# One order of steps per engine in a transformer block with fp32-split matmuls

## The chip, the cores and the metric

One Trainium2 chip, 8 cores, each running the same program on its own two of the sixteen batches; no core talks to another. The metric is the device time of the slowest core, in microseconds. Engines: TensorE (PE), VectorE (DVE), ScalarE (ACT), GpSimd (POOL), and SyncE (SP), which here only issues DMAs.

## The reference

Per batch of 256 tokens with 256 channels:

```
sa, ca, ga, sb, cb, gb = split(silu(c) @ wmod, 6)
ga, gb = sign(ga) * max(|ga|, 0.25), the same for gb
h = layernorm(x) * (1 + ca) + sa
q, k, v = h @ (codes * scales) + bias        # 16 heads of 128, scales per 32 rows
attn = softmax(q k^T / sqrt(128)) v          # per head
x = x + ga * (attn @ (codes * scales) + bo)
h = layernorm(x) * (1 + cb) + sb
f = relu(h @ ternary(W_fc).T) ** 2           # 1024 hidden, ternary over groups of 64
x = x + gb * (rms_norm(f) @ ternary(W_proj).T)
```

## The kernel before, in words

Nearly every operand of a large matmul is kept as two halves, a rounded one (fp32r, "hi") and the rest ("lo"), and each product is three matmuls: hi by hi, hi by lo, lo by hi. Each half costs an instruction: ACT writes the hi half (a copy out of PSUM or SBUF), then DVE subtracts it from the source and writes the lo half.

The weights of q, k, v and o come in 32 blocks of 512 KB (codes and scales, two heads each; `BLOCKS`). SP loads a block into one of four staging tiles (`w_stage`, `NST = 4`; a block may be loaded when the lo half of the block four before it has been written), POOL multiplies codes by scales (L437; block 0 on DVE, L662), ACT writes the hi half (L513), DVE the lo half (L643). A job is one projection product: q or k of one head for both batches (6 matmuls of 512 columns, L873) or v of two heads for one batch (12 of 256 columns, L885), into one of two PSUM banks (`a_ps`, `b_ps`) in turn; its split follows (L550 and L693, for v L542 and L699). The next job into a bank waits for the DVE half of the split.

A unit is one head of one batch, 32 in all; the last twelve are six heads of batch 0, then six of batch 1. Each unit runs: scores on PE (L912, 6 matmuls), maxima on DVE (L736), exp on ACT (L559), reciprocal on DVE (L741), normalisation on POOL (L451), 4 transposes on PE (L921), split of the probabilities (L565, L744), values on PE (L933), split of the values (L570, L749), output projection on PE (L947), added up in `y_ps`.

The start: x, c and the first third of `wmod` are loaded, PE runs 25 matmuls of zeros (L824), then the modulation (L830), four transposes per batch of the normalised x (L842); the modulated `h1` is written in fp32 (L525, L671), its hi half from that (L528), its lo half from both (L676). Then q and k of head 0, from whole blocks.

The gates `ga` and `gb` are computed as rows on two partitions (a job of L894's kind), signed on DVE (L721 to L730, `gate_signs`), stored to DRAM, and loaded back onto all 128 partitions; POOL then adds the gated output bias to x (`x1_seed`, L497). The ternary weights take 8 tiles, each through ACT, one PE matmul, DVE (L711, L714) and POOL (L459, L465).

The tail, per batch: gate and residual on DVE (L765, L773), statistics (L626, L629, L631), power on POOL (L470), normalisation on DVE (L637, two instructions), transposes (L961), `h2` in fp32, its hi and lo halves (L589, L782, L592, L786). The feed-forward runs in pieces of two hidden chunks (the last two of batch 1 are single): matmuls (L977), relu on ACT (L601), square on DVE (L793; piece 0's on ACT, L605), hi half on ACT (L610), lo half (L476 on POOL for pieces 0 to 2, else L798 on DVE), fourth power on ACT (L616) added up on POOL (L482, L486) and by PE (L1003), projection (L989). The last steps gate, scale and store (L809, L815).

All of this is ordered by one list, `PLAN_TABLE`. Each engine's program walks the same list and does its own part of each step:

```
for step, n in PLAN:
    if step == "scores":
...
    elif step == "weights" and n + LEAD < len(BLOCKS):
        product(n + LEAD)
```

So the halves of one split stand at one place of the list on ACT and on DVE, and POOL's product of a block stands two blocks ahead of its split.

## Time and profile before

| | |
|---|---|
| three runs, median | 211.09 us (210.34 to 226.24) |
| profiled execution, its own time | 211.22 us |
| span of its slowest core (core 3) | 209.4 us |
| spans of all eight cores | 206.1 to 209.4 us |
| PE busy in the span | 193.0 us, 92% |
| DVE, ACT, POOL busy | 169.2, 136.4, 119.5 us |
| moved by DMA | 22.57 MB |

The profile follows one execution on its slowest core. Busy is time with an instruction in flight; the span runs from the first instruction to the last and the run's own time is 1.8 us longer. Ends of matmuls are modelled, so a group of matmuls is best measured by the start of the next. "L873" is line 873 of the kernel before.

### The profile page before, as it was taken

What the parts mean: (1) busy time and instruction counts of PE and PEld (TensorE: products, weight loads), DVE (VectorE), ACT (ScalarE), POOL (GpSimd) and SP (SyncE); (2) the same over time, 40 slices, a digit from 0 to 9 for tenths busy, and PEclk for the clock granted to TensorE, in tenths of its full rate; (3) what the DMA queues carried; (4) which work ended last, traced back from release to release, by engine and by line L of the source; (5) the groups of instructions that cost most, each with busy time, mean ns of one, the idle gap of its engine ahead of it and who ended that gap; (6) DMA issues with size and microseconds to landing.
All of it is one profiled execution on the core that took longest, in us unless ns stands there. A gap on an engine that the chain in (4) does not pass through costs nothing.

```text
span 209.4 us, 4003 instructions; the slowest of 8 cores (206.1 to 209.4 us)
## 1 busy us (share of the span) xinstructions
PE 193.0 (92%) x1341; PEld 175.3 (84%) x1341; DVE 169.2 (81%) x301; ACT 136.4 (65%) x327; POOL 119.5 (57%) x108
## 2 busy tenths in 40 slices
PE   7594998999999999999999999999999999996992
PEld 5483897789899889898989789987999988985981
DVE  3479569899987998968899978888678799488594
ACT  2074177777775757885788589656757876774750
POOL 2246257755914958986767685593713144083781
PEclk9969699999999999999999999999999999997895
DMA  4865994459464250551074523600000000000002
GB/s 114 277 232 182 246 278 139 144 147 293 166 205 150 100 197 8 152 142 61 0 211 117 227 100 105 200 0 0 3 0 0 3 2 2 3 0 0 0 3 100
DMA packets 7627, 22.57 MB, mean 108 GB/s; under 512 B 1076, under 2 KB 1590, under 8 KB 7608
## 3 DMA queue, kind: packets, MB, share of 16 engines
q1 hardware_dynamic: 7608, 22.32, 34.6%
q8 instruction: 11, 0.18, 0.3%
q14 instruction: 8, 0.07, 0.1%
HBM read 21.79 MB, written 0.53 MB: 107 GB/s over the span
## 4 chain that ended last, share of the span: by engine, by line
PE 62%; DVE 20%; ACT 5%; issue 5%; DMA 3%; POOL 2%; SPq 1%; DVEq 0%; ACTq 0%; POOLq 0%
PE a_ps L873 10%; PE o_ps L933 8%; PE b_ps L873 8%; PE s_ps L912 7%; PE y_ps L947 7%; PE t_ps L921 5%; PE b_ps L885 4%; PE a_ps L885 4%; DMA wmod<-wmod 3%; DVE wk_lo L643 3%; DVE pT_lo L744 2%; DVE qT_lo L693 2%; DVE wq_lo L643 2%; PE y_ps L989 2%; PE a_ps L977 1%
## 5 line engine op out<-in xcount | busy, mean ns | idle before, releaser
L451 POOL TENSOR_TENSOR prob<-prob,row_inv 128x512 f32<-128x512 f32 x32 | 36.6, 1144 | 41.0 <-DVE row_inv L741 41.0
L437 POOL TENSOR_TENSOR w_stage<-w_stage 128x512 f32<-128x512 f32 x31 | 43.5, 1412 | 18.0 <-DMA w_stage<-wv_blocks 8.0
L559 ACT ACTIVATE prob<-s_ps,neg_max 128x256 f32<-128x256 f32 x64 | 29.7, 471 | 7.0 <-DVE neg_max L736 4.8
L565 ACT ACTIVATE pT_hi<-t_ps 128x512 fp32r<-128x512 f32 x32 | 19.1, 598 | 11.2 <-PE t_ps L921 11.2
L744 DVE TENSOR_TENSOR pT_lo<-t_ps,pT_hi 128x512 fp32r<-128x512 f32 x32 | 21.8, 680 | 5.5 <-ACT pT_hi L565 5.5
L736 DVE TENSOR_REDUCE neg_max<-s_ps 128x2 f32<-128x512 f32 x32 | 21.7, 680 | 2.4 <-PE s_ps L912 2.4
L921 PE MATMUL t_ps<-ident,prob 128*128 128x128 f32 x128 | 19.4, 274 | 1.0 <-DVE pT_lo L744 0.7
L749 DVE SCALAR_TENSOR_TENSOR oT_lo<-o_ps,bias,oT_hi 128x256 fp32r<-128x256 f32 x32 | 15.2, 474 | 5.7 <-ACT oT_hi L570 5.7
L570 ACT ACTIVATE oT_hi<-o_ps,bias 128x256 fp32r<-128x256 f32 x32 | 15.2, 474 | 6.3 <-PE o_ps L933 5.5
L912 PE MATMUL s_ps<-kT_hi,qT_hi 128*128 128x256 f32 x64 | 19.1, 299 | 0.0
L912 PE MATMUL s_ps<-kT_lo,qT_hi 128*128 128x256 f32 x64 | 18.1, 283 | 0.0
L912 PE MATMUL s_ps<-kT_hi,qT_lo 128*128 128x256 f32 x64 | 18.1, 282 | 0.0
L921 PEld LDWEIGHTS t_ps<-ident,prob 128*128 128x128 f32 x128 | 14.7, 140 | 2.7 <-issue 1.5
L933 PE MATMUL o_ps<-pT_hi,v_hi 128*128 128x256 f32 x64 | 13.9, 299 | 0.0
L459 POOL TENSOR_TENSOR tern_mask<-tern_mask,tern_scale 128x512 bf16<-128x512 bf16 x8 | 9.7, 1218 | 6.7 <-DVE tern_mask L714 6.7
L947 PE MATMUL y_ps<-wo_hi,oT_hi 128*128 128x256 f32 x64 | 13.5, 292 | 0.0
L947 PE MATMUL y_ps<-wo_lo,oT_hi 128*128 128x256 f32 x64 | 12.9, 283 | 0.0
L933 PE MATMUL o_ps<-pT_lo,v_hi 128*128 128x256 f32 x64 | 12.9, 283 | 0.0
L933 PE MATMUL o_ps<-pT_hi,v_lo 128*128 128x256 f32 x64 | 12.9, 282 | 0.0
L947 PE MATMUL y_ps<-wo_hi,oT_lo 128*128 128x256 f32 x64 | 12.9, 282 | 0.0
L559 ACT ACTIVATION_READ_ACCUMULATOR prob<-s_ps,neg_max 128x1 f32 x64 | 12.8, 200 | 0.0
L912 PEld LDWEIGHTS s_ps<-kT_lo,qT_hi 128*128 128x128 f32 x64 | 12.4, 193 | 0.3
(184 smaller groups left out, 564.4 us busy)
## 6 DMA issues: line engine op xcount, KB each, us to landing
w_stage<-wq_blocks SPq DMA_DIRECT2D x8, 512.0 KB, 3.6
w_stage<-wk_blocks SPq DMA_DIRECT2D x8, 512.0 KB, 4.1
w_stage<-wv_blocks SPq DMA_DIRECT2D x8, 512.0 KB, 4.3
w_stage<-wo_blocks SPq DMA_DIRECT2D x8, 512.0 KB, 4.5
wmod<-wmod SPq DMA_DIRECT2D x1, 1024.0 KB, 8.3
tern<-w_fc SPq DMA_DIRECT2D x4, 256.0 KB, 6.6
tern<-w_proj SPq DMA_DIRECT2D x4, 256.0 KB, 3.6
gates<-gates_dram SPq DMA_DIRECT2D x1, 768.0 KB, 4.0
```

The costliest lines, as they stand in the source:

```text
L437: pool.tensor_tensor(w_stage[b][:, 0:GW], w_stage[b][:, 0:GW], w_stage[b][:, GW:2 * GW], ALU.mult).then_inc(w_prod, 1)
L451: pool.tensor_tensor(prob[:, n % 2, :, :], prob[:, n % 2, :, :], row_inv[:, n % 2, :].unsqueeze(2).to_broadcast([P, QC, S]), ALU.mult).the ...
L559: e = act.activation(prob[:, n % 2, q, :], s_ps[n % 2][:, q * S:(q + 1) * S], ACT.Exp, bias=neg_max[:, n % 2, q:q + 1], accum_out=row_sum[ ...
L565: act.activation(pT[HI][:, n % 2, :], t_ps[:, :], ACT.Copy).then_inc(pT_hi, 1)
L736: dve.tensor_reduce(neg_max[:, n % 2, :], s_ps[n % 2][:, :].rearrange("p (q k) -> p q k", q=QC), AX.X, ALU.max, negate=True).then_inc(max_ ...
L744: dve.tensor_tensor(pT[LO][:, n % 2, :], t_ps[:, :], pT[HI][:, n % 2, :].bitcast(F32), ALU.subtract).then_inc(pT_lo, 1)
L873: mm = pe.matmul(ps[:, cols], weight(kind, of_w, h)[:, d, :], hT[of_h][:, d, cols], start=i == 0 and d == 0 and cols.start == 0, stop=i == ...
L885: mm = pe.matmul(ps[:, t * VG * HD:(t + 1) * VG * HD], hT[of_h][:, d, tokens], w["v"][of_w][pair % NRING["v"]][:, d * VG * HD:(d + 1) * VG ...
L912: mm = pe.matmul(s_ps[n % 2][:, q * S:(q + 1) * S], qT[a][:, qk_place(batch, h), q * P:(q + 1) * P], kT[b][:, qk_place(batch, h), :], star ...
L921: mm = pe.transpose(t_ps[:, k * S + q * P:k * S + (q + 1) * P], prob[:, n % 2, q, k * P:(k + 1) * P], ident[:, :])
L933: mm = pe.matmul(o_ps[:, 0:S], v[of_v][:, v_place(h // VG, batch).start + k, h % VG * HD:(h % VG + 1) * HD], pT[of_p][:, n % 2, k * S:(k + ...
L947: mm = pe.matmul(y_ps[batch][:, t * D:(t + 1) * D], oT[of_o][:, n % 2, t * P:(t + 1) * P], weight("o", of_w, h), start=h == 0 and t == 0 a ...
```

## The change

- The single list becomes five, one per engine (`PE_PLAN`, `ACT_PLAN`, `DVE_PLAN`, `POOL_PLAN`, `SP_PLAN`). The two halves of a split, the product of a block, its load and its use can each stand anywhere in their engine's list. Order of jobs and units changes too.
- First heads: blocks q 0 and k 0 are loaded, multiplied and split in halves of one head (four of 256 KB, `HALVES`); the products of the first two halves move to DVE. q and k of head 0 are made per batch (`Jka`, `Jqa`), batch 0 ahead of batch 1's transposes. `wmod` is two DRAM tensors; its first part is issued ahead of x of batch 1. c and the biases are loaded from ACT's queue.
- The hi half of `h1` and `h2` is written straight from PSUM (`Ha`, `Hb`, `Gha`, `Ghb`) with the fp32 form beside it (`Hc`, `Hd`, `Gfa`, `Gfb`).
- Gates: made as columns with the rest of the modulation (`Jm`, 16 matmuls of 2 columns), signed on 128 partitions in small instructions (`Gs`), spread by PE as transposes of a broadcast column (`Jg`, `Js`, 12 in all), copied by ACT (`Lg`); the gated bias is added to x by DVE (`Sd`). No DRAM round trip.
- Feed-forward: relu goes to its own tile `ra`; ACT squares that into the hi half (`Ra`) while DVE squares from PSUM (`Qd`). All lo halves are on DVE (`Rd`). Hi and lo parts of both matmul steps stand apart in PE's list. `sq` and `r` have 4 buffers for 3, and batch 1's pieces have five PSUM banks. Batch 1's projection has a bank for each half of the tokens, and the last steps run per half (`Zm`, `Zf`).

```
-LEAD = 2
+WARM_UP, WARM_HOLD = 25, 6
+NRA, NSQ, NR = 3, 4, 4
...
+HALVES = 4
+BLOCKS = [("q", 0, 0), ("k", 0, 0), ("q", 0, 1), ("k", 0, 1)] + [(m, g, None) for m, g in FULL[2:]]
...
-PLAN_TABLE = """
-    Jq0 Jk0 Lq0 w3 Lk0 Jk1
-    S0 Lk1 Jq1 M0
-    S1 Lq1 Jv0 E0 M1
-    S2 N0 w4 E1 Jq2 M2 N1 Lv0 T0
...
+PE_PLAN = """
+    Md.0 Tx.0 Kw.6 Jka.0 Jqa.0 Tx.1 Jv.0 S.0 Jk.1 Jka.1 Jqa.1 Jk.3 Jq.2 S.1 T.0 Jq.1 Jq.3 V.0 S.2 S.3 Jk.2 Jv.5
+    T.1 O.0 Jv.1 Jq.5 T.2 S.4 S.5 Jk.6 T.3 V.1 Jv.2 O.1 V.2 Jv.3 S.6 Jk.4 O.2 Jq.6 Jv.4 V.3 Jq.4 Jk.5 T.4 S.7
+    Jq.8 Jt.0 V.4 T.5 S.8 O.3 O.4 S.9 V.5 T.6 Jq.10 Jk.7 T.7 V.6 O.5 S.10 S.11 V.7 T.8 O.6 O.7 V.8 T.9 S.12 O.8
...
+    T.23 Jv.14 S.25 S.26 T.24 V.23 Jv.11 S.27 O.21 T.25 O.22 O.23 V.24 T.26 S.28 O.24 V.25 S.29 T.27 Jv.13 V.26
+    O.25 T.28 O.26 V.27 S.30 T.29 S.31 Jv.15 V.28 O.27 T.30 Tn.0 V.29 O.28 T.31 Fh.0 V.30 Fl.0 O.29 O.30 V.31
+    Ph.0 Pl.0 O.31 Fh.1 Fh.2 Fl.1 Fl.2 Ph.1 Fh.3 Fl.3 Tn.1 Ph.2 Pl.1 Pl.2 Ph.3 Fh.4 Fh.5 Pl.3 Fl.4 Fl.5 Fh.6
+    Fl.6 Fh.7 Fl.7 Fh.8 Ph.4 Fl.8 Ph.5 Pl.4 Pl.5 Ph.6 I.0 Pl.6 Ph.7 Ph.8 Pl.7 Pl.8 I.1 I.2 I.3
 """
-
-
...
+DVE_PLAN = """
+    Cs.0 Sx.0 Bq.0 Ax.0 Wu.0 Wu.1 Wl.0 Mc.0 Sx.1 Hb.0 Wl.1 Hd.0 Wl.2 Hl.0 Ax.1 Wl.3 Lkal.0 Hb.1 Wl.4 Lqal.0 Hd.1
+    Wl.5 Hl.1 M.0 Wl.6 Lvl.0 R.0 Lkl.1 Wl.7 Lqal.1 Lkal.1 Wl.8 Lkl.3 M.1 Lql.2 pl.0 R.1 Lql.1 Wl.10 Lql.3 ol.0
+    M.2 M.3 Wl.11 R.2 Wl.12 Lkl.2 Wl.9 Lvl.5 pl.1 R.3 Wl.14 Lvl.1 Lql.5 pl.2 M.4 Wl.15 Wl.16 M.5 R.4 Lkl.6 ol.1
...
+    M.27 Lvl.11 ol.23 pl.25 R.27 ol.24 pl.26 M.28 M.29 R.28 ol.25 pl.27 R.29 Lvl.13 ol.26 Ga.0 Gr.0 pl.28 Gt.0
+    M.30 ol.27 M.31 Gx.0 R.30 pl.29 R.31 Lvl.15 ol.28 Ghb.0 pl.30 Gfb.0 ol.29 Gl.0 pl.31 ol.30 Qd.0 Rd.0 ol.31
+    Ga.1 Gr.1 Gt.1 Qd.1 Qd.2 Gx.1 Rd.1 Rd.2 Ghb.1 Qd.3 Gfb.1 Rd.3 Gl.1 Zm.0 Zm.1 Qd.4 Qd.5 Rd.4 Rd.5 Qd.6 Rd.6
+    Qd.7 K.0 Qd.8 Rd.7 Rd.8 Zm.2 Zm.3 Zf.0 Zf.1 K.1 Zf.2 Zf.3
+"""
+POOL_PLAN = """
...
+POOL_PLAN = """
+    Px.0 Wu.2 Px.1 Wu.3 Wu.4 Wu.5 Wu.6 Wu.7 Wu.8 N.0 Wu.10 N.1 Wu.11 Wu.12 Wu.9 N.2 Wu.14 N.3 Wu.15 Wu.16 Wu.13
+    Wu.18 N.4 N.5 Wu.19 Wu.20 Wu.22 Wu.17 Wu.23 Wu.24 N.6 Wu.21 Wu.27 Tv.0 N.7 Wu.26 N.8 Wu.25 N.9 Wu.28 N.10
...
+SP_PLAN = """
+    Dx.0 Dm.0 Dw.0 Dw.1 Dx.1 Dw.2 Dw.3 Dw.4 Dw.5 Dw.6 Dw.7 Dw.8 Dm.1 Dw.9 Dw.10 Dw.11 Dw.12 Dw.14 Dt.0 Dt.1
+    Dw.15 Dw.16 Dw.13 Dw.18 Dt.2 Dt.3 Dw.19 Dw.20 Dw.22 Dw.17 Dw.23 Dw.24 Dw.21 Dw.27 Dw.26 Dw.25 Dw.28 Dw.30
+    Dw.32 Dw.31 Dt.4 Dt.5 Dw.29 Dw.33 Dt.6 Dt.7 Do.0 Do.1 Do.2 Do.3
...
+                elif step == "Dw":
+                    m, g, _ = BLOCKS[n]
+                    f = FULL_AT[m, g]
+                    if f >= NST:
+                        sp.wait_ge(w_lo, max(W_LO["Wl", i] for i in blocks_of(*FULL[f - NST])))
+                    sp.dma_start(w_stage[f % NST][:, :, :, :], blocks[m][g]).then_inc(w_in[f % NST], 16)
...
-                elif step == "gate_store":
-
-                    sp.wait_ge(gates_set, 5)
-                    sp.dma_start(gates_dram, gate_rows[:, :, :]).then_inc(gates_stored, 16)
-                elif step == "gate_load":
-                    sp.wait_ge(gates_stored, 16)
-                    sp.dma_start(gates[:, :, :, :].rearrange("p b k n -> p (b k n)"),
-                                 gates_dram.rearrange("b k n -> (b k n)").unsqueeze(0).to_broadcast(
...
-                elif step == "relu2_split" and n in LO_ON_POOL:
-                    count = PIECES[n][2]
-                    pool.wait_ge(r_hi, n + 1)
-                    wait(pool, r_lo, n)
-                    pool.tensor_tensor(r[LO][n % NR][:, 0:count, :], sq[n % NSQ][:, 0:count, :],
-                                       r[HI][n % NR][:, 0:count, :].bitcast(F32), ALU.subtract).then_inc(r_lo, 1)
...
+                if step == "Ha":
+                    act.wait_ge(mod1_set, 1)
+                    act.wait_ge(h1T_ready, DC * n + 1)
+                    act.activation(hT[HI][:, 0, n * S:(n + 1) * S], ln1_ps[n][0][:, 0:S], ACT.Identity,
+                                   scale=mod1[:, 1, 0, n:n + 1], bias=mod1[:, 0, 0, n:n + 1]).then_inc(h1_hi_act, 1)
+                elif step == "Hc":
+                    act.wait_ge(h1T_ready, DC * n + 1)
+                    act.activation(h1[:, 0, n * S:(n + 1) * S], ln1_ps[n][0][:, 0:S], ACT.Identity,
+                                   scale=mod1[:, 1, 0, n:n + 1], bias=mod1[:, 0, 0, n:n + 1]).then_inc(h1_f32_act, 1)
...
+                elif step == "Lg":
+                    act.wait_ge(job_ready, JOB["Jg", n])
+                    act.activation(gates[:, n, :, :], job_bank("Jg", n)[:, :].rearrange("p (k n) -> p k n", k=2),
+                                   ACT.Copy).then_inc(gates_copied, 1)
...
+                elif step == "Ra":
                     count = PIECES[n][2]
-                    act.wait_ge(sq_done, n + 1)
-                    wait(act, proj_done, n - NR + 1)
-                    act.activation(r[HI][n % NR][:, 0:count, :], sq[n % NSQ][:, 0:count, :], ACT.Copy).then_inc(r_hi, 1)
...
-            def gate_signs():
-
-                g = gate_rows[:, 0:2, :]
-                dve.wait_ge(job_lo, JOB_AT["gates", 0] + 1)
-                dve.tensor_scalar(sign[:, :, :], g, 0.0, 2.0, ALU.is_ge, ALU.mult).then_inc(gates_set, 1)
-                dve.wait_ge(gates_set, 1)
-                dve.tensor_scalar(sign[:, :, :], sign[:, :, :], -1.0, None, ALU.add).then_inc(gates_set, 1)
-                dve.wait_ge(gates_set, 2)
-                dve.tensor_tensor(g, g, sign[:, :, :], ALU.mult).then_inc(gates_set, 1)
-                dve.wait_ge(gates_set, 3)
-                dve.scalar_tensor_tensor(g, g, 0.25, sign[:, :, :], ALU.max, ALU.mult).then_inc(gates_set, 1)
-                dve.wait_ge(gates_set, 4)
-                dve.wait_ge(bo_in, 16)
-                dve.tensor_tensor(gate_rows[:, 2, :], gate_rows[:, 0, :], bo_row[:, :], ALU.mult).then_inc(gates_set, 1)
...
+                elif step == "Gs":
+
+                    raw = mod2[:, 0:4:3, :, :]
+                    dve.wait_ge(job_lo, PART_LO["Lm", 0])
+
+                    dve.tensor_scalar(gate_sign[:, :, :, :], raw, 0.0, -0.5, ALU.is_ge, ALU.add).then_inc(gates_set, 1)
+                    dve.wait_ge(gates_set, 1)
+                    dve.scalar_tensor_tensor(gate_mag[:, :, :, :], raw, 4.0, gate_sign[:, :, :, :],
+                                             ALU.mult, ALU.mult).then_inc(gates_set, 1)
+                    dve.wait_ge(gates_set, 2)
+                    dve.scalar_tensor_tensor(gate_cols[:, :, :, :], gate_mag[:, :, :, :], 0.5, gate_sign[:, :, :, :],
+                                             ALU.max, ALU.mult).then_inc(gates_set, 1)
+                    dve.wait_ge(gates_set, 3)
+                    dve.wait_ge(bias_in, 16)
+                    dve.tensor_tensor(gate_bo[:, :, :], gate_cols[:, 0, :, :],
+                                      bias[:, 3 * H:3 * H + DC].unsqueeze(2).to_broadcast([P, DC, B]),
...
+                elif step == "Sd":
+
+                    dve.wait_ge(job_ready, JOB["Js", 0])
+                    dve.wait_ge(xn1_ready, TC)
+                    for b in range(B):
+                        own_x1 = x1[:, b * QC:(b + 1) * QC, :]
+                        seed = job_bank("Js", 0)[:, b * D:(b + 1) * D].unsqueeze(1).to_broadcast([P, QC, D])
+                        add = dve.tensor_tensor(own_x1, own_x1, seed, ALU.add)
+                        add.then_inc(x1_seeded if b == 0 else job_lo, 1)
...
+                elif step == "Qd":
+
+                    count = PIECES[n][2]
                     dve.wait_ge(relu_done, n + 1)
-                    wait(dve, sq_done, n)
-                    dve.scalar_tensor_tensor(place, fc_out(n), 0.0, place, ALU.max, ALU.mult).then_inc(sq_done, 1)
-                elif step == "relu2_split" and n not in LO_ON_POOL:
+                    wait(dve, p4_done, n - NSQ + 1)
...
+                elif step == "Zm":
+
+                    b, t = n // QC, n % QC
+                    dve.wait_ge(proj_done, PROJ_COUNT[LAST_PIECE[b]] - (QC - 1 - t if b else 0))
+                    dve.tensor_tensor(xn2[b][:, t, :], proj_out(b, t), gates[:, b, 1, :], ALU.mult).then_inc(z_gated, 1)
+                elif step == "Zf":
+                    b, t = n // QC, n % QC
+                    dve.wait_ge(rms_rstd, b + 1)
                     dve.wait_ge(z_gated, n + 1)
-                    for t in range(n * QC, (n + 1) * QC):
-                        dve.scalar_tensor_tensor(x1[:, t, :], xn2[n][:, t % QC, :], rstd[:, 2, t:t + 1], x1[:, t, :],
...
+            def broadcast(ps, columns):
+
+                for i, column in enumerate(columns):
+                    mm = pe.transpose(ps[:, i * P:(i + 1) * P], column.to_broadcast([P, P]), ident[:, :])
+                return mm
...
+                elif step == "Jm":
+                    free_bank((step, n))
                     pe.wait_ge(wmod2_in, 16)
-                    for i, first in enumerate((0, 3 * D)):
```

## Rows read from the trace of the kernel before

**Rows 1.** Spans and mean granted TensorE clock of two of the cores

```profile
core 3: 209.4 us, clock 0.965
core 6: 206.1 us, clock 0.979
```

**Rows 2.** Stages: length, PE, PEld, DVE, ACT, POOL busy, clock, DMA share, GB/s

```profile
0.00:30.00 30.00, 23.49 (x128) 19.39 (x129) 18.85 (x40) 11.98 (x25) 11.10 (x20) 0.89 0.76 220
30.00:170.00 140.00, 137.66 (x974) 125.83 (x974) 120.52 (x205) 101.78 (x253) 89.61 (x72) 1.00 0.35 110
...
184.00:209.40 25.40, 18.30 (x134) 17.16 (x132) 18.67 (x33) 12.84 (x26) 14.91 (x13) 0.85 0.06 21
```

**Rows 3.** Timeline of the start: start us, duration, engine, line, tiles, idle before

```profile
8.95 2.16 PE L830 MATMUL t_ps<-cT,wmod 128*128 128x2 f32 x16 [2.38 <-DMA wmod<-wmod]
...
10.83 0.69 DVE L662 TENSOR_TENSOR w_stage<-w_stage 128x512 f32<-128x512 f32 x1 [2.92 <-DMA w_stage<-wq_blocks]
...
12.33 1.28 POOL L437 TENSOR_TENSOR w_stage<-w_stage 128x512 f32<-128x512 f32 x1 [5.19 <-DMA w_stage<-wk_blocks]
...
12.76 0.63 ACT L528 ACTIVATE hT_hi<-h 128x512 fp32r<-128x512 f32 x1
...
16.39 1.77 DVE L643 SCALAR_TENSOR_TENSOR wk_lo<-w_stage,wk_hi 128x512 fp32r<-128x512 f32 x1
```

**Rows 4.** The chain that ended last, in order of time: start us, us, what

```profile
21.04 2.93 PE a_ps L873 x6
23.97 0.83 PE s_ps L912 x6
...
30.44 0.45 PE t_ps L921 x4
...
40.65 1.82 PE b_ps L894 x8
...
62.38 1.68 PE a_ps L830 x16
```

**Rows 5.** Stages as in rows 2, 30 to 40 us and 50 to 60 us

```profile
30.00:40.00 10.00, 9.42 (x64) 8.30 (x64) 8.36 (x13) 6.54 (x18) 7.43 (x7) 1.00 0.61 186
...
50.00:60.00 10.00, 9.52 (x68) 8.56 (x67) 9.68 (x16) 6.59 (x15) 8.13 (x7) 1.00 0.58 188
```

**Rows 6.** DVE's timeline at the gates

```profile
49.30 1.67 DVE L727 SCALAR_TENSOR_TENSOR gate_rows<-gate_rows,sign 2x512 f32<-2x512 f32 x1
51.00 1.15 DVE L730 TENSOR_TENSOR gate_rows<-gate_rows,bo_row 2x256 f32<-2x256 f32 x1
```

**Rows 7.** Timeline of the tail

```profile
175.53 1.24 DVE L637 TENSOR_SCALAR xn<-x,mv,rstd 128x256 f32<-128x256 f32 x2
...
183.74 0.40 PE L947 MATMUL y_ps<-wo_hi,oT_lo 128*128 128x256 f32 x2
183.93 3.01 POOL L476 TENSOR_TENSOR r_lo<-sq,r_hi 128x512 fp32r<-128x512 f32 x2 [7.64 <-ACT r_hi L610]
...
187.72 1.26 POOL L482 TENSOR_TENSOR p_sum<-p_sum,p 128x512 f32<-128x512 f32 x1
187.80 2.61 DVE L637 TENSOR_SCALAR xn<-x,mv,rstd 128x256 f32<-128x256 f32 x2 [0.19 <-POOL rstd L470]
...
190.46 0.66 PE L961 MATMUL s_ps<-ident,xn 128*128 128x128 f32 x4 [2.49 <-DVE xn L637]
...
206.17 0.88 DVE L815 SCALAR_TENSOR_TENSOR x<-xn,rstd,x 128x256 f32<-128x256 f32 x2
```

**Rows 8.** DMA issues of the first 60 us: KB each, median us from issue to landing

```profile
w_stage<-wq_blocks SPq DMA_DIRECT2D x5, 512.0 KB, 8.0
w_stage<-wk_blocks SPq DMA_DIRECT2D x5, 512.0 KB, 4.1
```

**Rows 9.** Lo halves of the weights: line, tiles, count | busy us, mean ns | idle before

```profile
L643 DVE SCALAR_TENSOR_TENSOR wk_lo<-w_stage,wk_hi 128x512 fp32r<-128x512 f32 x8 | 10.7, 1332 | 0.0
...
L643 DVE SCALAR_TENSOR_TENSOR wo_lo<-w_stage,wo_hi 128x512 fp32r<-128x512 f32 x8 | 6.9, 864 | 0.9 <-ACT wo_hi L513 0.9
```

More of the change, by code:

```diff
@@ L220, in build_adaln_block @@
         oT = both("oT", [P, 2, S])
[L221 removed]
         x1 = own("x1", [P, TC, D], F32)
[L223 removed]
+        gates = own("gates", [P, B, 2, D], F32)
         w1_at = top[0]
```

948 lines of the change are left out of this document (492 added, 456 removed).

## The prediction, made before the result was known

> **What bounds the kernel now.** I read the cores first. All eight do the same work, and the slowest, core 3, shows the lowest of the two clocks printed and 3.3 us more than core 6 [rows 1]: a few microseconds hang on TensorE's clock, not on work. Then the busy time by stage [rows 2]. From 30 to 170 us PE is busy 137.7 of 140 us: PE's own instructions bound this stage, and reordering can win at most the 2.3 us of idle there, plus what hides inside jobs (below). The two ends are different: to 30 us PE is busy 23.5 us, much of it zeros and half-clock matmuls (mean clock 0.89), and from 184 us on 18.3 of 25.4 us at 0.85. So the ends hold what can be won.
>
> The start is a chain through the load of `wmod`, for which PE waits 2.38 us, the modulation and the weights [rows 3]; the first scores start at 23.97 us and the first transposes of probabilities at 30.44 us [rows 4]. After 30 us DVE is nearly as full as PE: 9.68 of 10 us between 50 and 60 us [rows 5]. That is what the change must get past.
>
> The sums below go from the profiled execution, 211.2 us with a span of 209.4. It lies 0.1 us above the median of the runs, so the same differences hold for the median.
>
> **Start: half blocks, and hi halves straight from PSUM.** `wmod` had 0.5 MB of x ahead of it and now has 0.25 MB. Block q 0 landed at 10.83 us, block k 0 at 12.33 us [rows 3]: 1.5 to 2.0 us per 0.5 MB. So `wmod` comes 0.8 to 1.0 us earlier, the modulation starts at about 8.0 us and ends at 10.1 us. The hi half no longer waits for a fp32 copy, which saves the 0.63 us step [rows 3], but DVE has batch 1's statistics ahead of `Hb.0`, and x of batch 1 now comes behind wmod and two half blocks: 1.25 MB before it, so about 10.8 us, and the first product starts near 12.7 us. From there DVE sets the pace. Before the first scores it has 3 half-size lo halves, `Hd`, two `Hl`, batch 1's normalisation, the first block v and two splits of head 0: I add them up one after the other (0.4 for a half-size one, 0.7 for a full one, taken from the 0.69 us product of the full block [rows 3]) and come to 18.7 us for `S.0`, against 23.97 us [rows 4].
>
> The first transposes wait for POOL. `N.0` stands behind the product of block o 0 (`Wu.8`), whose load waits until the lo half of v 0 is written, at about 17.7 us; landing takes 4.1 us, as block k's median [rows 8], the product 1.28 us [rows 3], the normalisation about as long: `T.0` at 24.5 us. It stood at 30.44 us, and PE has by then done one unit's scores (0.7 us) less than before: **5.2 us gained**. The ends: with a landing of 8.0 us, as block q's median [rows 8], `T.0` comes at 28.5 us and 1.2 us are left; if the loads run closer together than before, 6 us. I take 5.2 because in this stretch only one load is on its way at a time, as for the k blocks.
>
> **What is late next.** Behind `T.0` PE has 6.3 us of work up to `Jv.5`, at 30.9 us. That job needs block v 2, the twelfth piece in the queue: 7.2 MB moved by then, behind the 1 MB rest of wmod. The core moved 6.6 MB (220 GB/s) in the first 30 us [rows 2], with gaps. Without gaps it lands at 29 to 30 us, and product and split add 2.5 us. PE waits 0.5 to 2 us; I take 1.0. It replaces the 0.6 us of idle in the same stretch of the kernel before [rows 5]. **Net +0.4 us.**
>
> **Gates.** Removed: five DVE instructions on two partitions, 1.67 and 1.15 us for the last two [rows 6], about 4.4 us of DVE with the copy out of PSUM; two DMAs; two POOL additions. They stood where PE lost 0.5 us of 10 [rows 5], which I give back: −0.5 us. The gate product of 1.82 us [rows 4] goes; the modulation job doubles from 1.7 us [rows 4] to 3.4: −0.1 us. Added on PE: 12 transposes at 0.11 us, a quarter of the 0.45 us of a unit's four [rows 4]: +1.35 us, in a stage where PE is the bound, so all of it counts. Small DVE instructions (`Lm`, `Gs`), two additions of 0.7 us (`Sd`) and two ACT copies lie beside PE work: nothing, as long as their bank is not wanted within about 1 us. **Net +0.75 us.** Loads on ACT's queue cost two issues while ACT has nothing else to do: c's chain ends long before `wmod` lands.
>
> **Order in the middle.** The lists take a split's DVE half away from where its ACT half stands. The gain has the 2.3 us of idle less what is counted already as its end, plus stalls within jobs; the loss is open. Between +3 and −3 us, I take zero: DVE's load from 30 us on stays what it was (4.4 us less for the gates, against 1.4 for `Sd` and the extra `h2` forms).
>
> **Tail.** From the end of batch 0's and 1's last output projection (183.74 us) to the end there are 25.4 us. `Ga`, `Gr`, statistics, power and `Gx` follow; `Gx` took 2.61 us here and 1.24 us for batch 0 [rows 7]. In that stretch POOL ran adds and lo halves at 1.26 and 1.5 us each; the change leaves POOL only the adds. I give `Gx` 1.3 us, or 2.0 if an add meets it: `Tn.1` comes at 5.8 to 6.5 us behind the last projection, not 6.7 [rows 7]. Then the list has one projection piece (0.96 us: 8 matmuls at 0.12) done earlier than before. Against that, lo halves of pieces 0 to 2 go to DVE, 2 us in all, some of it ahead of `Ghb.1`; and at the very end both halves of batch 0 are finished ahead of batch 1's mean square, which costs about 0.8 us (two such instructions took 0.88 us [rows 7]). Piece by piece I come to 22.1 us to the last write where it was 23.1: **−1.0 us**, between 0 and −2.8. The separate square (`Ra` beside `Qd`) takes 0.7 us off the way to a hi half, which ACT, with 15 feed-forward instructions in the last 12 us, mostly eats. Shorter waits keep the clock up at least in part: **−0.5 us**, of the 3.3 us by which cores differ [rows 1]; it could be 0 or 2.
>
> **Sum:** −5.2 + 0.4 + 0.75 + 0 − 1.0 − 0.5 = −5.55, so 211.2 − 5.6 = 205.6 and for the median **205.5 us**.
>
> **A rule against it.** `Gx` doubles while POOL runs; the lo half of a weight block takes 1.77 us right beside POOL's products, where a product of the same size took 0.69 us with POOL idle [rows 3]. The Trainium skill, page "SBUF — State Buffer", section "Who interferes with whom", says that a DVE instruction with two SBUF inputs contends with a GpSimd instruction that reads SBUF, and that the later one blocks until the first is done. The trace agrees, by the 2.61 us of `Gx` as well. The change has more such DVE instructions (two half products, three lo halves) and lets POOL's products stand anywhere; the rule alone would make the second rival below.
>
> **The rivals.**
>
> *The start's gain is given back (209 us).* DVE is at 9.68 of 10 us [rows 5]. If PE starts its main stage 5 us earlier, DVE must do 30 to 60 us' work with less idle time to draw on: its idle of 11 us in the first 30 [rows 2] has to be used in full. If half of it stays idle because loads come too late, PE waits 3 to 4 us between 25 and 60 us: 205.5 + 3.5 = 209. For it: the fill of DVE. Against: the gate steps leave exactly that stretch.
>
> *DVE is locked out by POOL (216 us).* If lo halves of weights take 1.77 us throughout instead of about 1.0 on average (the means of the four kinds lie between 0.86 and 1.33 us [rows 9]), the first 17 blocks cost 13 us more DVE time, of which 4.4 (gates) and 2.3 (idle) are covered: 6.5 us late, and 3 to 4 us more over the other blocks, where DVE has 19 us idle in 140 [rows 2]. 205.5 + 10 = 215.5 to 216. It decides from a mean of about 1.6 us per block. Against: POOL's total work shrinks.
>
> *The separate orders pay in the middle and the clock stays up (202 us).* Taking 2 of the 2.3 us of idle, and 1.5 us more at the tail: 205.5 − 3.5.
>
> *The change doesn't do what it says:* half blocks are no help if `wmod` and x of batch 1 set the first product anyway. Then `S.0` comes at about 21 us and the result is that of the first rival.
>
> **How the numbers follow.** Forecast (203 to 207.5 us) 0.45; start given back, or no help (207.5 to 211) 0.27; better middle (up to 203) 0.18; locked out or another order fault (above 211) 0.10. A measurement of this kernel tells 2%, 4.2 us, from no change: faster means under 206.9. That is 0.18 and nearly nine tenths of the forecast's 0.45: 0.57. Slower (over 215.3) 0.09, between them 0.34. The range, 201 to 210.5 us, takes the forecast, most of the better case and most of the given-back start.
>
> **What would show it.** `S.0` before 20 us and `T.0` before 26 us show the start; PE idle near `Jv.5` the load. PE idle from 30 to 170 us of 1 to 3 us says the middle held; over 5 us says the first rival. The mean of the lo-half instruction: 1.0 us, or 1.6 for the lock. `Gx.1` at 1.3 us, and 22 us from the last output projection to the last write, show the tail. Wrong altogether if the slowest core's clock falls again behind a new wait.

## The result, and the profile of the changed kernel

The change made the kernel slower. Its runs took 222.24, 222.32, 223.44 and 234.99 us, those of the kernel before beside them, on the same chip, 210.34, 211.09, 212.19 and 226.24 us. In some executions, whatever the kernel, the cores of one die show a lower granted clock and the time is some per cent longer, as in the last one of each kernel here; ratios compare only the others. The ratio is 1.054, 95% interval 1.045 to 1.063. 205.5 us was forecast, 201 to 210.5 the range. The profiled execution took 222.3 us, its slowest core's span is 220.5.

The page of cores, which answers to [rows 1], shows it first:

```profile
core 4: 220.5 us, clock 0.921
...
core 7: 211.2 us, clock 0.968
```

The cores now lie 9.3 us apart instead of 3.3, and the clock of the slowest went from 0.965 to 0.921. So the change seems to have made the time hang on something in which equal programs differ. The stages of core 4, in the columns of [rows 2] and [rows 5]:

```profile
0.00:30.00 30.00, 22.61 (x110) 19.20 (x111) 18.91 (x43) 10.92 (x24) 10.89 (x20) 0.72 0.65 181
...
30.00:170.00 140.00, 135.11 (x917) 123.36 (x916) 115.06 (x197) 97.50 (x239) 85.03 (x69) 0.96 0.34 113
194.00:220.50 26.50, 18.93 (x138) 17.90 (x136) 19.51 (x38) 12.56 (x26) 12.16 (x10) 0.86 0.06 20
```

To 30 us PE did 110 matmuls, not 128, at a mean clock of 0.72 for 0.89. From 30 to 170 us its idle time grew from 2.3 to 4.9 us, and its clock fell below 1.00, which it never did before.

**Where the time went.** Busy time hides a matmul that runs at half clock, so I counted work instead: matmuls started by a time, at undisturbed prices (0.23 us for 512 columns, 0.12 for 256, 0.11 for 128 or 2), taken from that time. The matmuls of zeros count as no work. What is left is time without work, in us:

| by | core 3 before | core 4 changed | median of eight before | of eight changed |
|---|---|---|---|---|
| 30 us | 17.0 | 19.3 | 15.9 | 17.2 |
| 90 us | 20.4 | 27.4 | 18.7 | 23.8 |
| 110 us | 20.9 | 30.8 | 19.7 | 27.6 |
| 180 us | 23.0 | 31.7 | 21.9 | 28.5 |

Between the two slowest cores 2.3 us were lost by 30 us, 4.7 more by 90 and 2.9 in the gate stage; 1.2 came back by 180, and 0.6 went again by the end of the last output projection. The gates' added matmuls (16 of two columns, 12 transposes) are 3.1 us of work on top, less the 1.8 us of the gate product that is gone. The tail lost 0.6. These come to about the 11.1 us between the two spans.

**The start.** Timeline of core 4, answering to [rows 3] and [rows 4]:

```profile
9.43 3.54 PE L838 MATMUL t_ps<-cT,wmod 128*128 128x2 f32 x16 [3.66 <-DMA wmod<-wmod]
16.16 5.10 POOL L461 TENSOR_TENSOR w_stage<-w_stage 128x256 f32<-128x256 f32 x4
16.35 1.21 DVE L666 TENSOR_TENSOR hT_lo<-h,hT_hi 128x512 fp32r<-128x512 f32 x1
17.48 2.66 DVE L629 TENSOR_SCALAR xn<-x,mv,rstd 128x256 f32<-128x256 f32 x2
20.06 1.49 DVE L674 SCALAR_TENSOR_TENSOR wk_lo<-w_stage,wk_hi 128x256 fp32r<-128x256 f32 x1
24.73 0.41 PE L958 MATMUL s_ps<-kT_hi,qT_hi 128*128 128x256 f32 x1
32.41 0.60 PE L969 MATMUL t_ps<-ident,prob 128*128 128x128 f32 x4
```

The first scores come at 24.73 us and the first transposes at 32.41, where 18.7 and 24.5 were forecast. On the eight cores the first scores lie at 21.4 to 24.7 us (before: 22.3 to 23.8) and the first transposes at 28.4 to 32.4 (before: 28.7 to 30.3). While POOL works through four products (one of a half block, three of whole ones), DVE's normalisation takes 2.66 us, and a half-size lo half 1.49 for the 0.41 it takes alone. Between first scores and first transposes PE is idle for only 0.16 us. The modulation starts at 9.43 us here, 7.75 to 9.68 on the eight cores, where it was 8.35 to 9.61: on three of them `wmod` came no earlier than before.

**The loads.** SP's queue on the same core (each row is an issue):

```profile
16.45 0.33 SPq L420 DMA_DIRECT2D w_stage<-wk_blocks  x1
21.57 0.33 SPq L420 DMA_DIRECT2D w_stage<-wv_blocks  x1
...
23.39 0.43 SPq L411 DMA_DIRECT2D wmod<-wmod  x1
```

A staging tile is free when the lo half of everything in it is written, and with half blocks that is the second half's, the 20.06 us row above. So block k 1 goes out at 16.45 us, behind the second lo half of q 0, and block v 1 at 21.57, behind that of k 0 (in the kernel before block k 0's lo half ended at 18.16 us). This is read from the trace; no run has whole first blocks and all else as here. The DMA engines stood nearly still ahead of it, and then everything came at once:

```profile
20.00:24.00 4.00, 3.23 (x14) 2.72 (x14) 4.00 (x8) 2.01 (x4) 1.26 (x1) 0.50 0.04 6
24.00:28.00 4.00, 4.00 (x25) 3.73 (x24) 3.00 (x6) 2.49 (x7) 0.36 (x1) 0.84 1.01 289
```

The chain that ended last runs through that crowd (start, us, what):

```profile
27.21 9.14 DMA w_stage<-wk_blocks
...
38.71 4.60 POOL w_stage L461 x3
```

**The gates.** PE's timeline, where there were rows of gates and a job of 16 before:

```profile
97.27 3.98 PE L838 MATMUL b_ps<-cT,wmod 128*128 128x2 f32 x32
...
102.96 1.05 PE L874 MATMUL a_ps<-hT_hi,wk_lo 128*128 128x512 f32 x2
104.19 1.09 PE L881 MATMUL b_ps<-ident,gate_cols 128*128 128x128 f32 x4 [0.17 <-DVE gate_cols L714]
```

```profile
98.00:100.00 2.00, 2.00 (x20) 2.00 (x20) 0.67 (x2) 0.00 (x0) 0.00 (x0) 1.00 0.21 35
100.00:102.00 2.00, 2.00 (x11) 1.90 (x11) 0.68 (x4) 0.00 (x0) 0.58 (x1) 0.60 0.63 227
102.00:104.00 2.00, 2.00 (x5) 1.00 (x4) 1.93 (x3) 0.63 (x1) 1.81 (x2) 0.50 0.00 0
```

Behind the 32 two-column matmuls the granted clock falls to 0.50, the lower level (1.2 GHz), with no idle time of PE before it. The next job's pairs take 1.05 us, not 0.62 as at full clock. This happens on six of the eight cores. The Trainium skill, page "TensorE: Matmul & The Clock Gate", section "What's actually happening", says that the gate goes by how busy PE has been; what the profile counts as busy can't be that measure here, since it is 2.00 of 2.00 in each of these slices.

On cores 6 and 7 the clock stays at 1.00 behind the same 32 matmuls, yet the columns are spread little sooner. Core 7:

```profile
90.34 3.63 PE L838 MATMUL b_ps<-cT,wmod 128*128 128x2 f32 x32
...
94.35 0.99 DVE L709 TENSOR_SCALAR gate_sign<-mod 128x8 f32<-128x8 f32 x1
95.28 1.26 POOL L461 TENSOR_TENSOR w_stage<-w_stage 128x512 f32<-128x512 f32 x1
95.38 1.18 DVE L711 SCALAR_TENSOR_TENSOR gate_mag<-mod,gate_sign 128x8 f32<-128x8 f32 x1
96.60 0.17 DVE L714 SCALAR_TENSOR_TENSOR gate_cols<-gate_mag,gate_sign 128x8 f32<-128x8 f32 x1
96.91 0.62 PE L881 MATMUL b_ps<-ident,gate_cols 128*128 128x128 f32 x4 [1.44 <-DVE gate_cols L714]
```

```profile
94.00:96.00 2.00, 1.47 (x6) 0.86 (x6) 1.92 (x5) 0.59 (x2) 1.85 (x2) 1.00 0.10 39
```

Two of the three small sign steps run beside a POOL product and take 0.99 and 1.18 us, the third, of the same size, 0.17. From the modulation to the spread it is 6.57 us here, and 6.56 to 7.59 on the cores where the clock falls. So here DVE's signs set that stretch; where PE is slower it waits less for them (0.17 us on core 4). What the clock costs shows behind it. Unit 14's transposes, on core 7 and on core 4:

```profile
115.45 0.60 PE L969 MATMUL t_ps<-ident,prob 128*128 128x128 f32 x4
124.16 0.60 PE L969 MATMUL t_ps<-ident,prob 128*128 128x128 f32 x4
```

From the start of the modulation to them cores 6 and 7 take 25.1 us and the six others 26.9 to 27.4; the fall costs 1.8 to 2.3 us.

**The tail**, answering to [rows 7]:

```profile
198.42 0.73 DVE L629 TENSOR_SCALAR xn<-x,mv,rstd 128x256 f32<-128x256 f32 x2
198.84 5.77 POOL L481 TENSOR_TENSOR p_sum<-p_sum,p 128x512 f32<-128x512 f32 x3 [0.76 <-ACT p L607]
201.78 1.71 DVE L807 TENSOR_TENSOR r_lo<-sq,r_hi 128x512 fp32r<-128x512 f32 x1
203.41 1.76 DVE L793 TENSOR_TENSOR h2T_lo<-h,h2T_hi 128x512 fp32r<-128x512 f32 x1
205.22 0.74 PE L1033 MATMUL a_ps<-h2T_lo,w1T 128*128 128x256 f32 x4 [0.94 <-DVE h2T_lo L793]
```

Batch 1's normalisation fell from 2.61 to 0.73 us, more than forecast. Then POOL's three additions (1.9 us each; one took 1.26 in [rows 7]) meet DVE's lo halves, which take 1.71 and 1.76 us, and PE waits for both, 0.71 us for the first and 0.94 for the second. From the end of the last output projection (194.65 us) to the end there are 25.85 us. Measured the same way there were 25.26 before (from 184.14 us; 183.74 in the prediction is the start of that row).

### The profile page after: what moved, and what is told of

The parts are those of the page before. It is cut to its first block, busy times and chain, and to the rows that moved or that the text cites. A ratio compares the mean times of both kernels' runs of the same rounds, so it can differ in the third digit from the quotient of the medians.

```text
span 220.5 us, 4121 instructions; the slowest of 8 cores (211.2 to 220.5 us)
## 1 busy us (share of the span) xinstructions
PE 200.5 (91%) x1359; PEld 183.9 (83%) x1359; DVE 172.8 (78%) x318; ACT 137.6 (62%) x331; POOL 114.2 (52%) x104
## 4 chain that ended last, share of the span: by engine, by line
PE 40%; DVE 21%; POOL 13%; DMA 12%; issue 7%; ACT 4%; DVEq 0%; POOLq 0%; SPq 0%; ACTq 0%
DMA w_stage<-wk_blocks 7%; PE o_ps L983 6%; PE y_ps L997 5%; PE b_ps L874 5%; PE s_ps L958 5%; POOL w_stage L461 5%; PE a_ps L923 5%; DMA wmod<-wmod 4%; PE t_ps L969 4%; DVE wk_lo L674 3%; PE a_ps L874 3%; POOL prob L464 3%; DMA w_stage<-wv_blocks 2%; PE b_ps L838 2%; DVE xn L629 2%
## 5 line engine op out<-in xcount | busy, mean ns | idle before, releaser
L461 POOL TENSOR_TENSOR w_stage<-w_stage 128x512 f32<-128x512 f32 (+1 forms) x32 | 44.1, 1391 | 22.9 <-DMA w_stage<-wk_blocks 8.2
L464 POOL TENSOR_TENSOR prob<-prob,row_inv 128x512 f32<-128x512 f32 x32 | 35.8, 1124 | 30.8 <-DVE row_inv L749 30.5
L752 DVE TENSOR_TENSOR pT_lo<-t_ps,pT_hi 128x512 fp32r<-128x512 f32 x32 | 21.9, 684 | 3.2 <-ACT pT_hi L564 3.0
L744 DVE TENSOR_REDUCE neg_max<-s_ps 128x2 f32<-128x512 f32 x32 | 21.4, 680 | 2.3 <-PE s_ps L958 2.3
L969 PE MATMUL t_ps<-ident,prob 128*128 128x128 f32 x128 | 20.2, 282 | 0.5 <-DVE pT_lo L752 0.3
L969 PEld LDWEIGHTS t_ps<-ident,prob 128*128 128x128 f32 x128 | 15.6, 146 | 1.7 <-issue 0.5
L450 POOL TENSOR_TENSOR rstd<-veps,neg_half 128x2 f32<-128x2 f32 x6 | 4.5, 754 | 22.8 <-DVE veps L623 21.2
L997 PE MATMUL y_ps<-wo_hi,oT_hi 128*128 128x256 f32 x64 | 14.3, 306 | 0.0
L997 PE MATMUL y_ps<-wo_hi,oT_lo 128*128 128x256 f32 x64 | 13.6, 295 | 0.6 <-DVE oT_lo L757 0.6
L958 PEld LDWEIGHTS s_ps<-kT_hi,qT_hi 128*128 128x128 f32 x64 | 12.4, 194 | 1.4 <-issue 0.7
```

The lines of the kernel that those rows point to most:

```text
L461: pool.tensor_tensor(stage(n, 0), stage(n, 0), stage(n, 1), ALU.mult).then_inc(prod_pool, 1)
L464: pool.tensor_tensor(prob[:, n % 2, :, :], prob[:, n % 2, :, :], row_inv[:, n % 2, :].unsqueeze(2).to_broadcast([P, QC, S]), ALU.mult).the ...
L744: dve.tensor_reduce(neg_max[:, n % 2, :], s_ps[n % 2][:, :].rearrange("p (q k) -> p q k", q=QC), AX.X, ALU.max, negate=True).then_inc(max_ ...
L752: dve.tensor_tensor(pT[LO][:, n % 2, :], t_ps[:, :], pT[HI][:, n % 2, :].bitcast(F32), ALU.subtract).then_inc(pT_lo, 1)
L958: mm = pe.matmul(s_ps[n % 2][:, q * S:(q + 1) * S], qT[a][:, qk_place(batch, h), q * P:(q + 1) * P], kT[b][:, qk_place(batch, h), :], star ...
L969: mm = pe.transpose(t_ps[:, k * S + q * P:k * S + (q + 1) * P], prob[:, n % 2, q, k * P:(k + 1) * P], ident[:, :])
```

## The experiments

Each ratio is to the kernel before, run on the same chip. The changed kernel's own is 1.054 ± 0.009, so differences under 1% between two of these kernels say little.

### c and the biases from SP's queue

```
-            act.dma_start(cT_raw..., c_t).then_inc(c_in, 16)
+                    if n == 0:
+                        sp.dma_start(cT_raw..., c_t).then_inc(c_in, 16)
...
-    Cs.0 Sx.0 Bq.0 Ax.0 ...
+    Sx.0 Cs.0 Ax.0 Bq.0 ...
```

DVE's list is changed too: batch 0's statistics stand ahead of the first step that needs c.

> The changed kernel (1.054 of before) with c and the biases loaded from SP's queue again, c right behind the first x, and DVE's statistics of batch 0 ahead of its first use of c. Theory (the start is lost to a late c and to DVE's fixed order): c's exp at 3.7 us on every core instead of 4.1 to 8.1, the first scores 1 to 3 us earlier on the late cores, slowest core 2 us shorter, ratio 1.045, and the spread between cores smaller. Rival (wmod's landing sets the start, c is hidden): 1.054, no change.

Median 223.2 us, 219.0 to 228.1, too scattered for a ratio. On the slowest core c's exponential now ran at 4.7 us, where it had run at 7.4. The spans drew together (212.8 to 217.2 us in the profiled run of 219.0 us). No gain can be claimed.

### wmod's second part behind the 23rd block

```
-    ... Dw.7 Dw.8 Dm.1 Dw.9 ... Dw.24 Dw.21 Dw.27
+    ... Dw.7 Dw.8 Dw.9 ... Dw.24 Dw.21 Dm.1 Dw.27
```

> The changed kernel with the 1 MB rest of wmod loaded ten blocks later. Theory (from 25 to 60 us the weight blocks wait in a full DMA queue, and units 1 to 3 wait for blocks): block k 2 lands some 3.7 us earlier, the second transposes come 3 us earlier, ratio 1.040. Rival (DVE and the splits bound that stretch, as between 30 and 60 us before): under 1 us, ratio 1.050 to 1.054.

221.6 us, ratio 1.048 (1.040 to 1.055): 0.7% better at the middle values, which the two intervals don't tell from nothing. The 1 MB is not the main thing.

### The modulation job in two halves of 16

```
-    Jk.10 Jv.6 V.11 Jm.0 Jk.9 Jg.1 T.12 O.9 O.10
+    Jk.10 Jv.6 Jma.0 V.11 O.9 Jm.0 Jk.9 Jg.1 T.12 O.10
```

> The changed kernel with the 16 two-column modulation matmuls done in two parts of 8 with one unit's values and one output projection between them. Theory (3.8 us of two-column matmuls in a row let TensorE's clock fall to 1.2 GHz for the next 6 us): clock stays at 1.0 from 97 to 110 us, 3 us gained on the slowest cores, ratio 1.040. Rival (the loss at 100 us is the wait for the gate columns and their transposes, 1.3 us): ratio 1.052 or more, with the clock falling all the same.

224.8 us, ratio 1.065 (1.060 to 1.071), the wrong way. The clock fell on four of the eight cores, on two of them behind the first 16 already (0.52 from 94 to 96 us on core 3), and PE then waited 1.4 us for the gate columns on six cores:

```profile
101.93 0.62 PE L881 MATMUL b_ps<-ident,gate_cols 128*128 128x128 f32 x4 [1.43 <-DVE gate_cols L714]
```

### POOL's fifth product held until batch 1 is normalised

```
                     wait_for_block(pool, n)
+                    if n == 4:
+                        pool.wait_ge(xn1_ready, TC)
```

> The changed kernel with one wait more: POOL's product of block v 0 waits until DVE has normalised x of batch 1, so the two do not overlap. Theory (POOL's products run back to back lock DVE out: normalisation 2.65 us instead of 0.73): the two normalisation instructions take 0.74 us again, the lo half of k 0's second half comes 1.5 to 2 us earlier, with it the next loads; ratio 1.047. Rival (the product is itself on the path, so holding it costs what the normalisation gains): 1.054 or above.

221.9 us, ratio 1.052 (1.046 to 1.058), no difference. Where it took hold (core 1) the same DVE steps shrank to 0.72 and 0.41 us, so POOL's product is what stretches them:

```profile
15.41 0.72 DVE L631 TENSOR_SCALAR xn<-x,mv,rstd 128x256 f32<-128x256 f32 x2
16.06 0.41 DVE L676 SCALAR_TENSOR_TENSOR wk_lo<-w_stage,wk_hi 128x256 fp32r<-128x256 f32 x1
```

But POOL's products come later by as much, and the lo halves behind them meet them.

### The gate step in the first 40 us, alone and with both start edits

```
-    ... V.11 Jm.0 Jk.9 Jg.1 T.12 O.9 O.10 Js.0 ... O.11 Jg.0 Jk.8
+    ... V.0 S.2 Jm.0 S.3 Jk.2 Jg.1 Jv.5 T.1 Js.0 O.0 Jg.0 Jv.1 ...
```

> The whole gate step (the 32 two-column matmuls, the signs, the 12 spread transposes and the addition into x) stands in the first 40 us, where PE waits for weight blocks anyway; nothing else moves. If the gate step costs its 3 to 4 us because it stands in a stage where PE is never idle and leaves the clock at 1.2 GHz there, 3 to 4 us come back: 218.5 to 219.5 us beside the changed kernel's 222.9, granted clock 1.00 from 90 to 110 us. If the gate work displaces as much at the new place (wmod's second load lands only near 30 us, and the first banks are wanted by jobs), the time stays within 1 us of 222.9 and the first transposes of unit 1 come later than before.

> Three edits together: the gate step in the first 40 us, c loaded from SP's queue behind the first half of x, and POOL's fifth product held until batch 1's normalisation is done. If start and gates add up as separate causes, this gives 3.5 us (gates) and 1 to 2 us (start, and the later cores no longer apart): 217 to 218.5 us. If the order in the middle decides what an earlier start is worth, it stays above 219.5 us.

223.7 and 222.8 us, ratios 1.064 (1.056 to 1.071) and 1.060 (1.056 to 1.063). The clock stays at 1.00 from 90 to 110 us, but as much is lost at the new place. On six of the eight cores the clock falls there behind the 32, with no wait of PE ahead of it; on the two others PE, with the gate columns done, waits some 3 us for a split (core 3, below) and runs at half clock behind that.

```profile
42.07 0.62 PE L880 MATMUL a_ps<-ident,gate_cols 128*128 128x128 f32 x4
45.78 1.22 PE L922 MATMUL b_ps<-wv_hi,hT_hi 128*128 128x256 f32 x4 [3.09 <-DVE kT_lo L687]
```

### The order of before in the middle

Each engine's list is written out from the old plan from the first scores to unit 29; `Jg0` becomes `Jm.0`, `Jm0` becomes `Jg.1 Js.0`.

> The five lists are written so that the middle of the kernel (from the first scores to unit 29) stands in the order of the kernel before, half of a split beside half, products two blocks ahead; the gates' new steps stand where the old ones stood. The start from half blocks, the new gate instructions, the new forms of h and the whole tail stay as changed. If the new order is what costs the time, this gives 212 to 214 us (the kernel before plus 1.4 us of gate transposes, plus up to 1 us of start). If the instructions of the change cost it (half blocks, gates, feed-forward), it stays at 220 to 223 us.

223.4 us, ratio 1.063 (1.059 to 1.067). My start of it was clumsy: first scores at 26 to 29 us. But from 30 to 120 us its cores lose 4.2 to 8.3 us of PE time by the count above, where the changed kernel's lose 6.2 to 12.9 and the kernel before 3.5 to 5.1. At 120 us it and the changed kernel stand at nearly the same place (medians of 26.9 and 27.5 us without work, against 20.3 in the kernel before): what the old order loses less in the middle, this kernel had lost before (20.7 us by 30 us).

### The gates left out

```
-                    modulation(job_bank(step, n), wmod2, 4 * DC)
+                    modulation(job_bank(step, n), wmod2, range(DC, 3 * DC))
...
+            pool.memset(gates[:, :, :, :], 1.0).then_inc(gates_copied, 1)
```

> Leaves out the gates: they are 1.0 everywhere and the output bias is not added, so 16 of the 32 two-column matmuls, the signs, the 12 spread transposes, their copies and the two additions into x are gone from their places; all else as in the changed kernel. It prices the gate step. My forecast gave it +0.75 us net, of which 1.35 us transposes; by the trace of the changed kernel it costs about 3.5 us on most cores. First reading: 221.5 us; second: 218 to 219.5 us with the clock at 1.00 through the stretch near 100 us; and if a drop of the clock stays behind the 16 matmuls that are left, 220 us.

217.4 us, ratio 1.033 (1.028 to 1.038): the gate step costs 2.2%, some 4.6 us (2.4 to 6.8 by the two intervals). That is its whole price. The kernel before pays for its gates as well (1.82 us of matmuls, 0.5 us of idle by the prediction's reading), and no run leaves them out there; against it the new gate step costs about 2.3 us, an estimate. The same stretch of PE up to unit 14's transposes, on core 5:

```profile
95.50 1.84 PE L836 MATMUL b_ps<-cT,wmod 128*128 128x2 f32 x16
...
117.09 0.60 PE L967 MATMUL t_ps<-ident,prob 128*128 128x128 f32 x4
```

Behind its 16 two-column matmuls the clock stays at 1.00 on all eight cores. From the modulation to unit 14's transposes it is 21.6 us here, 25.1 on the changed kernel's two cores whose clock stayed up, and 26.9 to 27.4 on its others. So the step costs 3.5 us where the clock holds, of which 3.2 are its own matmuls, and 5.3 to 5.8 where it falls.

### More matmuls of zeros at the start

```
-WARM_UP, WARM_HOLD = 25, 6
+WARM_UP, WARM_HOLD = 45, 6      # and Kw.14 for Kw.6
```

> 45 matmuls of zeros at the start for 25, and 14 ahead of the first product for 6: they fill PE's idle time and add none of the kernel's work. In the changed kernel the granted clock is 0.50 from 8 or 10 us to 20 or 24 us, in the kernel before only from 10 to 14 us. If the low clock is why the start brings nothing, the clock now stays at 1.00 through most of it, the first scores come at 19 to 20 us, the first transposes near 26.5, and the time falls by 1.5 to 2.5 us to some 221. If DVE, POOL and the loads set the start, the clock is higher and the first transposes still come at 28 to 30 us.

> Leaves out the gates as before (1.0 everywhere, no output bias added) and has c on SP's queue and the longer run of zeros. With gates out alone the kernel still stood 3.3% over the kernel before, and its best core (core 2) already had a span of 208.6 us: the rest was the start on the slow cores. If c's late landing and the clock are that rest, this gives 209 to 212 us, within 1% of the kernel before. If 215 us or more stay, the loads between 27 and 60 us are the larger part.

> The kernel before, with 45 and 16 matmuls of zeros for 25 and 8. There the clock is 0.50 from 10 to 14 us and once more near 22 us on the slowest core. If the clock at the start is worth something, the first scores come 0.5 to 1.5 us earlier and the time is 209.5 to 210.5 us for 210.9; if the load of wmod and DVE set the start, no change.

222.9, 217.1 and 211.8 us, ratios 1.060 (1.054 to 1.067), 1.032 (1.024 to 1.040) and 1.005 (1.001 to 1.009). The second of these also leaves the gates out and loads c as in the first experiment; the third is the kernel before, with 45 and 16 matmuls of zeros for 25 and 8. With the clock at 1.00 to 14 us and beyond, the first scores came no earlier (20.7 to 24.7 us in the first, 21.0 on core 6 of the second, below). There PE simply waits at the higher clock:

```profile
12.00:14.00 2.00, 1.05 (x8) 0.57 (x5) 1.97 (x7) 0.75 (x2) 1.90 (x4) 1.00 0.76 311
14.00:16.00 2.00, 0.01 (x1) 0.01 (x1) 2.00 (x3) 0.42 (x1) 2.00 (x2) 1.00 0.28 76
```

DVE and POOL are full in both slices: they set the start, and the low clock there was a consequence.

### The modulation job in four pieces of 8

```
-    Jk.10 Jv.6 V.11 Jm.0 Jk.9 Jg.1 T.12 O.9 O.10
+    Jk.10 Jv.6 Jma.0 V.11 Jma.1 O.9 Jma.2 O.10 Jm.0 Jk.9 T.12 Jg.1
```

> The 32 two-column matmuls stand in four groups of 8, with a unit's values or output projection between them, and unit 12's transposes ahead of the spread. Wherever the 32 stood together (three places in three kernels) the granted clock fell to 0.50 within 4 us and stayed there for 5 to 7 us; behind 16 alone it did not. If they must be close together to bring it down, the clock stays at 1.00 here, and 2.5 to 3.5 us come back: 219.5 to 220.5 us. If the groups are still too close, as the two halves of the earlier split were, the time stays at 222 to 225.

222.9 us, too scattered for a ratio, no gain. The clock stays at 1.00 on seven of the eight cores, as the theory had it (on core 1 it falls to 0.50 behind the last group), but other work has been used up as filler and PE waits 1.0 us for the signs on those seven:

```profile
105.85 0.62 PE L881 MATMUL b_ps<-ident,gate_cols 128*128 128x128 f32 x4 [1.01 <-DVE gate_cols L714]
```

The expectation says that the clock fell wherever the 32 stood together. By the traces it fell in each of the three kernels, but on six or seven of the eight cores, not on all.

### Job v 5 later

```
-    ... Jk.2 Jv.5 T.1 O.0 Jv.1 Jq.5 T.2
+    ... Jk.2 T.1 O.0 Jv.1 Jq.5 Jv.5 T.2
```

> Job v 5, its splits, and product, hi and lo half of its block (v 2, the twelfth piece) and of block o 1 stand some steps later in the lists, behind unit 1's transposes and behind the normalisations of units 2 and 3; loads as in the changed kernel. If it is the early job that holds PE at unit 1, the transposes of unit 1 come at 30 to 34 us for 37 to 44, and the time falls by 2 to 3 us to 220 to 221. If the loads are simply late on the slow cores, PE waits a little later for the same block and the time stays at 222 to 223.

> The late job v 5 and wmod's second 1 MB load behind the 23rd block. The two touch the same wait: PE at unit 1. If bytes ahead of the twelfth block and the job's early place add up, unit 1's transposes come at 30 to 33 us on all cores, and 218.5 to 220.5 us. If one of them alone already takes what there is, 220 to 221.5, as the later load alone gave 221.6.

230.3 us, ratio 1.092 (1.084 to 1.100), and 227.3 in the profiled run of the second: far slower, neither theory's case. PE waited 7.3 us in one piece, now for the split of v 5, which I had put behind the weight splits of later blocks. Unit 1's transposes came earlier (35 to 39 us) and unit 2's at 49 to 56. These two runs say nothing about the loads; they say that in such lists a job can't be moved without its splits' neighbours.

### The changed start, then the order of before

PE's list begins `... Tx.1 Jv.0 S.0 Jka.1 Jqa.1 Jk.1 S.1 Jq.1 S.2`, then follows the old plan.

> The changed start as far as the first scores (batch 0's scores ahead of batch 1's jobs), then the order of the kernel before to unit 29, then the changed tail. The earlier run with the order of before had its first scores at 26 to 29 us, because batch 1's jobs stood ahead of them, but lost no more than the kernel before from 30 to 60 us. If start and middle add up, the first scores come at 21 to 24 us, unit 1's transposes at 30 to 33, and the time is 216 to 218: the kernel before plus the gate step. If it stays at 221 or more, the instructions and not their order cost the time in the middle too.

> As the run before it, and leaves out the gates (1.0 everywhere, no output bias added). If the order of the start's and middle's steps and the gate step are the whole difference, this gives 210 to 212.5 us, equal to the kernel before. If 214 or more, something in the new instructions or the tail is left.

221.9 and 217.6 us, ratios 1.058 (1.050 to 1.065) and 1.037 (1.031 to 1.042). The first scores are back at 21 to 26 us, yet the first transposes come at 32 to 39. The order in the middle alone does not bring the time back, and the gate step costs the same 2% (4.4 us) inside another order. The start was again later than in the kernel before, so a cost of the new order that hides behind the start is not excluded.

### More staging tiles

```
-NST = 4
+NST = 8        # in the kernel before: 6
```

> The changed kernel with eight staging tiles for four: loads 5 to 8 and wmod's second part go out without waiting for a lo half, and each later load waits for a block eight before it. If the hand-over of the staging tiles holds the loads back, unit 1's transposes come at 30 to 34 us for 37 to 44, the cores come closer together, and the time falls by 4 to 6 us to 217 to 219. If the memory itself is the limit in that stretch, the same bytes only queue elsewhere (the first block later, perhaps): 221 to 224.

> The kernel before with six staging tiles for four (eight don't fit there). Its loads 4 and 5 go out at 6 to 7 us for 14 and 18 us. It lost 2.5 to 4 us of PE time between 30 and 60 us, part of it behind loads: if that is the hand-over too, 208 to 210 us and faster than both kernels; if its order already fits four tiles, 210 to 211.5, no change.

The changed kernel: 218.7 us, ratio 1.037 (1.029 to 1.045), 1.7% or 3.7 us less (1 to 6 us by the two intervals). The kernel before, given six tiles since it has no room for eight: 211.3 us, ratio 1.000 (0.996 to 1.003), nothing. With eight tiles the cores lie within 1.5 us in the profiled run, and within 3.3 to 5.5 in the others (5.7 to 9.3 in the changed kernel):

```profile
core 1: 215.0 us, clock 0.939
core 2: 213.5 us, clock 0.956
```

Block k 1 goes out at 7.98 us for 16.45 and wmod's second part at 10.20 for 23.39, into the time when the DMA engines had stood still:

```profile
10.20 0.58 SPq L411 DMA_DIRECT2D wmod<-wmod  x1
```

```profile
20.00:24.00 4.00, 3.38 (x20) 2.76 (x18) 4.00 (x6) 2.16 (x5) 2.83 (x3) 0.84 0.92 315
```

From 30 to 90 us PE's time without work grows by 3.9 to 5.2 us on the eight cores, for 4.5 to 9.7 in the changed kernel and 2.6 to 3.5 in the kernel before. Unit 1's transposes stay at 37 to 40 us, though PE is not idle ahead of them: their place was a poor measure, since the new order has more jobs in front of them.

## Why the prediction was wrong

**Start, −5.2 us: it failed here first, in both numbers.** "I add them up one after the other" used times that DVE's steps take alone. Beside POOL's products three of them took 5.4 us instead of 1.8 (0.68, 0.73 and 0.41 alone). And "the first transposes wait for POOL" priced `T.0` by POOL's chain only; PE has 7 us of its own work between first scores and first transposes (7.1 to 7.7 measured), so 24.5 us could not be reached with scores at 18.7. Measured: 28.4 to 32.4 us, and 2.3 us lost by 30 us on the slowest core, 1.3 at the median of the eight, where 5.2 were to be gained. `wmod` landed at 9.3 us on the slowest core, not at 8.0. The rival "the change doesn't do what it says" has the scores right ("about 21 us", measured 21.4 to 24.7) and the time far off (209).

**Net +0.4 us at `Jv.5`: the right place, a term far too small.** I reckoned bytes at 220 GB/s "with gaps" and did not ask when SP may issue. The hand-over of the four tiles set the loads: eight tiles gave 3.7 us back (1 to 6), where six gave the kernel before nothing. That it is the second half blocks which hold them is read from the trace. The rival "the start's gain is given back" names this wait, at 3.5 us, but it subtracts it from a gain that never came.

**Gates, +0.75 us: mis-sized.** The term is a difference to the old gate step, and its new work alone comes to 1.7 + 1.35 = 3.05 us. The whole step measures 4.6 us (2.4 to 6.8), and 4.4 inside another order; against the old one that is about 2.3, an estimate. Its work was priced well: where the clock held, the step took 3.5 us. What the term for the modulation job missed is what 32 such matmuls do to the clock, 1.8 to 2.3 us more on six of eight cores. That "all of it counts" for the transposes held. That small DVE steps cost nothing beside PE work failed: PE waited up to 1.44 us for the signs, in this kernel too.

**Middle order, 0: not refuted and not shown.** Two kernels with the old order came out the same in total, but with later starts of their own. **Tail, −1.0 us: failed by what is late next.** `Gx` gained 1.9 us, more than the term; the same lock then hit `r_lo` and `h2T_lo`, and the tail lost 0.6. **Clock, −0.5 us: wrong sign.** The slowest core's clock went from 0.965 to 0.921 behind new waits and the 32 small matmuls, the case named at the prediction's end.

**The rule against the change.** DVE steps that read two SBUF inputs, and the normalisation with its one large SBUF input, take 0.9 to 2.7 us beside a POOL product and 0.4 to 0.7 us without. The Trainium skill, page "SBUF — State Buffer", section "Who interferes with whom", says that two SBUF inputs contend with a GpSimd instruction that reads SBUF, and that a `tensor_scalar` (the normalisation's kind) can contend too, when its operands let it use both ports. The trace agrees with both. I let the rule decide only by the mean over all blocks (1.6 us), which stayed at 1.02 us for whole blocks, as in the kernel before. It worked through a few steps at the start and in the tail, where nothing else was ready.

**The sum.** Of 5.4% the gate step holds 2.2 with its whole price (about 1.1 above the old gate step's, an estimate) and the staging tiles 1.7 (0.5 to 3.0), each shown by taking it away alone; they were not taken away together. Some 2.6%, 5 to 6 us, is not settled, and its cause stays open. With eight tiles the median core by the count above is still 2.2 us behind the kernel before at 30 us, loses 1.9 more to 90 us, 1.1 in the gate stage and 1.2 in the gates' added matmuls, and has 1.0 back by 180 us. How that divides between the start's DVE steps and the order in the middle no run shows. No gain came from the clock at the start, c's queue, wmod's place or the old order in the middle. No version tried beats the kernel before.

## What to carry to other kernels

Cutting a first load into halves shortens the first step and can lengthen the hold on the buffer: before pricing the gain, follow each buffer to the step that frees it and to the load that waits for that. Price a chain of DVE steps beside GpSimd at the locked duration, and a start by every engine's own list, not by the slowest-looking one. If equal cores drift apart after a change, look for a queue that starts late and then crowds.

## What was not expected of the hardware

- The granted clock falls to 0.50 behind 32 two-column fp32 matmuls in a row with PE never idle before: on six of eight cores in the changed kernel (97 us), on six with the gates early (some 40 us), on seven in the order of before, on four with the changed start and the order of before behind it. On the two others of the changed kernel it stayed at 1.00 behind the same 32.
- Behind 16 of them it stayed at 1.00 on all eight cores of the kernel before (62 us) and of the one without gates; it fell on one core of the kernel without gates that has the old order in the middle. With the job in two halves of 16 it fell on four, on two of them behind the first half. In four groups of 8 between other matmuls it fell on one core.
- A DVE step on 128x8 elements takes 0.99 or 1.18 us beside a POOL product, and 0.17 without.
- A higher clock during a start that waits for DVE brings nothing: 1.00 for 0.50 moved the first scores by less than cores differ.
